# Splitting the broadcast rows, rotating the TensorE loop and reordering the start of a fused two-layer kernel

## The chip, the cores and the metric

One core of one Trainium2 chip. The metric is the device time of one launch in microseconds. The kernel before was timed in three runs, and a fourth execution was profiled.

## The reference, cut to what matters

There are 8 batches of 512 tokens with 256 features, and one condition vector of 128 numbers per batch. The first layer mixes heads within each token, the second is a low-rank adapter; both have weights that depend on the condition.

```python
style = s @ aff_w.T + aff_b                       # per batch, k and o each
demod = rsqrt(sum((w * style) ** 2, axis=2) + EPS)
kx = (x @ (w * style * demod).T + b)              # B, N, 16 heads, 16
A = softmax(einsum('bnhd,bnjd->bnhj', kx, kx) / 4)
att = einsum('bnhj,bnjd->bnhd', A, kx)
x = x + modulated_linear(att, s, o_aff_w, o_aff_b, o_w, o_b)
w_down = down_project * (s @ down_gamma) + s @ down_beta
w_up = up_project * (s @ up_gamma) + s @ up_beta
x = x + (relu(x @ w_down) @ w_up + x)
```

## The kernel before, in words

Everything is float32. The five engines run hand-written programs that meet at semaphores; the order in each program is fixed by hand. Tokens of a batch are held in two halves b (NB = 2) of two tiles u (NU = 2) each.

TensorE (`_(pe)`, L272 to L519). First it writes the identity into the PSUM banks of `ps_proj` with `set_written_bits` (L288, eight transposes of 128 columns) and runs four more in `keep_busy(4)` (L283). Then come `styles`, `demodulation_sums`, `first_row(0)`, `first_row(1)` (L306: each spreads the key demodulation of one batch over all partitions), `project(0, 0)` and `project(0, 1)` (L326: the keys of the two halves of batch 0) and `condition_rows` (L314: the adapter's per-batch rows). A batch e then passes through `scores(e)` (L338, 128 small products in two halves), `transpose_probs(e)` (L357), `attend(e)` (L367, 128 small products), `transpose_att(e)` (L385), `output_projection(e)` (L396), `adapter_down(e)` and `adapter_up(e)` (L449, L460). Batches 1 to 6 run in a hardware loop of three turns with two batches each (L503); `step(e)` (L485) interleaves batch e with the output side of batch e-1 and the projection of e+1. `transpose_att(0)` stands straight ahead of the loop, `scores(7)` and the rest of batch 7 straight behind it. All other engines' programs are written out batch by batch.

VectorE (`_(dve)`, L724). It computes styles, key weights (`key_weights`, L744), the transposed keys (`keys`, L758), one of four copies of them for batches 0 and 1 (`last_key_copy`, L770), the values (L781), the softmax's maxima and differences (`softmax_shift`, L789), the row sums, the transposed attention (L815), the normalisation (L821) and the two residuals. At its start both styles and the bit masks stand ahead of `demodulation(0)`, and `key_weights(1)` stands ahead of `demodulation(1)` and of the first keys.

ScalarE (`_(act)`, L521). It takes square roots, exponentials, seeds `ps_proj` with the bias (`seed_bias`, L551), makes `xb` (`residual_input`, L588), spreads keys into the block-diagonal `key_k` (`spread_keys`, L597: four copies per half, three for batches 0 and 1) and moves the transposes out of PSUM. GpSimd (`_(pool)`, L678) masks the keys into `key_q` (`place_queries`, L705, two products per half) and makes the adapter's weights (`adapter_weights`, L689).

SyncE issues the transfers in one fixed order (L205 to L270): x of batches 0 and 1, the four placements of the values of batch 0 (`place_values`, L223), then, once the eight rows of per-batch numbers have been written to DRAM, `load_rows` of batches 2 and 0 (L215), which spreads one row of 896 numbers over all 128 partitions; then x of batch 2, `load_rows(1)`, the values of batch 1, and so on. A row holds the adapter's gammas and betas and, in columns 128 to 383 (`DM_K`), the key demodulation that `key_weights(e)` needs for e of 2 and more. There are four row buffers (`AHEAD`).

Of the kernel before, what the change touches and what calls it, by code (L numbers as in the profile page):

```python
# [5 lines left out]
ALU = mybir.AluOpType  # L6
ACT = mybir.ActivationFunctionType
AX = mybir.AxisListType
# [13 lines left out]
AHEAD = 4  # L22
# [11 lines left out]
DG, DB, DM_K, UG, UB = 0, HID, 2 * HID, F + 2 * HID, 2 * F + 2 * HID  # L34
# [38 lines left out]
def build(nc, x, style_in, wT_in, k_b, adapter_in, out):  # L73
    ctx = ExitStack()
    with ctx:
# [34 lines left out]
        row_bc = [sb(f"row_bc{i}", ROWS) for i in range(AHEAD)]  # L110
# [38 lines left out]
        rows_in = [sem(f"rows_in{i}") for i in range(AHEAD)]  # L149
# [32 lines left out]
        last_key_k_ready = sem("last_key_k_ready")  # L182
# [22 lines left out]
        @block.sync  # L205
        def _(sp):

            def load_x(e):
                if e >= 2:

                    sp.wait_ge(proj_mm, after(e - 2, 2, 2))
                    sp.wait_ge(xb_ready, after(e - 2, 1, 1))
                sp.dma_start(xT[e % 2][:, :, :], x[e]).then_inc(x_in[e % 2], 16)

            def load_rows(e):  # L215
                if e >= AHEAD:
# [36 lines left out]
            sp.wait_ge(rows_stored, 16)  # L253
            load_rows(2)
            load_rows(0)
            for e in range(B + 1):
                if 1 <= e and e + 2 < B:
                    load_rows(e + 2)
                if e + 2 < B:
                    load_x(e + 2)  # L260
                if e == 1:
                    load_rows(1)
                if e + 1 < B:
                    place_values(e + 1)
                if 1 <= e < B:
                    store_out(e - 1)
            for u in range(NU):
                store_last(B - 1, u)
            for parity in range(2):
                sp.wait_ge(out_free[parity], 32 * (B // 2))  # L270

        @block.tensor  # L272
        def _(pe):
# [9 lines left out]
            def keep_busy(n):  # L283

                for i in range(n):
                    nc.tensor.transpose(ps_scores[:, 0].rearrange("p q a h -> p (q a h)")[:, 0:P], ident[:, :], ident[:, :])
# [27 lines left out]
            def condition_rows():  # L314

                pe.wait_ge(adapter_in_sb, 16)
                pe.wait_ge(root_ready, 2)
                nc.tensor.matmul(ps_adapter[0:B, 0, :], condT, cond_w[:, 2 * HID:COND_COLS],
                                 start=True, stop=True).then_inc(cond_mm, 1)
                nc.tensor.matmul(ps_adapter[0:B, 1, 0:2 * HID], condT, cond_w[:, 0:2 * HID], start=True, stop=True)  # L320
# [17 lines left out]
            def scores(e):  # L338

                for b in range(NB):  # L340
                    pe.wait_ge(key_q_ready, after(e, 2, b + 1))
                    pe.wait_ge(key_k_ready, after(e, 2, b + 1))
                    if not isinstance(e, Batch) and e == 0:
                        pe.wait_ge(last_key_k_ready, b + 1)
# [129 lines left out]
            keep_busy(4)  # L474
# [4 lines left out]
            first_row(1)  # L479
            demodulation_sums(1)  # L480
            project(0, 0)
            project(0, 1)
            condition_rows()

            def step(e):  # L485
                scores(e)
# [7 lines left out]
                adapter_up(e + -1)  # L494

# [4 lines left out]
            attend(0)  # L500
            transpose_att(0)
            pe.wait_ge(last_key_k_ready, 4)
# [3 lines left out]
            scores(B - 1)  # L506
# [15 lines left out]
        def _(act):  # L522
# [74 lines left out]
            def spread_keys(e, b):  # L597
# [4 lines left out]
                for a in range(NA if e >= 2 else NA - 1):  # L602
# [43 lines left out]
            residual_input(0)  # L646
# [32 lines left out]
        def _(pool):  # L679
# [9 lines left out]
            def adapter_weights(e):  # L689

                bc = row_bc[e % AHEAD]
                if e == 0:
                    pool.wait_ge(adapter_in_sb, 16)
                pool.wait_ge(rows_in[e % AHEAD], dma_done(e, AHEAD))
                if e >= 2:
                    pool.wait_ge(up_mm, after(e - 2, 2, 2))
                gamma, beta = (bc[:, c:c + HID].unsqueeze(1).to_broadcast([P, KC, HID]) for c in (DG, DB))
                nc.gpsimd.tensor_tensor(w_down[e % 2][:, :, :], down, gamma, ALU.mult)
                nc.gpsimd.tensor_tensor(w_up[e % 2][:, :], up, bc[:, UG:UG + F], ALU.mult).then_inc(pool_step, 1)
                pool.wait_ge(pool_step, after(e, 1, 1))  # L700
                nc.gpsimd.tensor_tensor(w_down[e % 2][:, :, :], w_down[e % 2][:, :, :], beta, ALU.add)
                nc.gpsimd.tensor_tensor(w_up[e % 2][:, :], w_up[e % 2][:, :], bc[:, UB:UB + F],
                                        ALU.add).then_inc(adapter_ready, 1)

            def place_queries(e, b):  # L705
# [4 lines left out]
                for u in range(NU):  # L710
# [14 lines left out]
        def _(dve):  # L725

            for ko in range(2):
# [7 lines left out]
            dve.wait_ge(ident_ready, 1)  # L735
            nc.vector.tensor_reduce(bit_mask[:, :], ident[:, :].rearrange("p (x v j) -> p v x j", v=2, j=16),
                                    AX.XY, ALU.add).then_inc(masks_ready, 1)
# [6 lines left out]
            def key_weights(e):  # L744
# [4 lines left out]
                else:  # L749
                    dve.wait_ge(rows_in[e % AHEAD], dma_done(e, AHEAD))  # L750
                    dve.wait_ge(proj_mm, after(e - 2, 2, 2))
                    row = row_bc[e % AHEAD][:, DM_K:DM_K + F]
# [5 lines left out]
            def keys(e, b):  # L758

                dve.wait_ge(proj_mm, after(e, 2, b + 1))  # L760
                if e >= 1:

                    dve.wait_ge(key_q_ready, after(e - 1, 2, b + 1))
                    if e <= 2:
                        dve.wait_ge(last_key_k_ready, after(e - 1, 2, b + 1))
# [4 lines left out]
            def last_key_copy(e, b):  # L770
# [6 lines left out]
                a = NA - 1  # L777
                part = slice(a * 32, (a + 1) * 32)
                nc.vector.tensor_copy(key_k[part, b, a], keyT[part, b]).then_inc(last_key_k_ready, 1)
# [119 lines left out]
            last_key_copy(1, 0)  # L899
            row_sums(0)  # L900
            keys(1, 1)
            last_key_copy(1, 1)
# [75 lines left out]
```

## Time and profile before

| what | us |
|---|---|
| median of three runs | 158.46 |
| lowest and highest | 157.68 and 158.89 |
| the profiled execution's own time | 159.6 |
| span of the profiled execution | 157.8 |

The span runs from the first to the last instruction of the core; the execution's own time has 1.8 us around it. The profile page gives the busy time of each engine: PE is TensorE's matrix products and PEld its weight loads.
### The profile page before, as it was taken

To read this page: it belongs to the slowest core of one execution; us is meant where nothing else is said; L and a number is where in the kernel's file an instruction comes from. 1 tells how busy PE (TensorE), PEld (TensorE's weight loads), DVE (VectorE), ACT (ScalarE), POOL (GpSimd) and SP (SyncE) were. 2 spreads that over 40 slices of the span, in tenths; PEclk is the share of its full clock that TensorE was granted. 3 is DMA by queue.
4 is the path that set the end of the run, shared out by engine and by line. 5 is a ranking of instruction groups with operands and counts; after the bars stand their busy time and mean duration, and the time that the engine had idled before them with its cause. 6 is when DMAs were issued, how large, how long until landed. Compare 5 with 4: busy or idle time off the path is not lost.

```text
span 157.8 us, 5976 instructions
## 1 busy us (share of the span) xinstructions
PE 140.2 (89%) x2570; PEld 103.9 (66%) x2570; DVE 115.8 (73%) x183; ACT 108.5 (69%) x184; POOL 61.7 (39%) x73
## 2 busy tenths in 40 slices
PE   6779989808999999999999999999999998986970
PEld 6678757707568756876787487848785877554840
DVE  0032297991778999799989998988999796666641
ACT  3146579945387969986988698979897987490210
POOL 8910462770005650574058204911590259400000
PEclk9999999995999999999999999999999999999997
DMA  5950006838144067229613950484054005400304
GB/s 129 291 213 0 0 15 130 229 141 209 45 130 132 17 174 244 88 45 255 170 46 66 262 185 3 96 245 175 2 117 151 0 0 111 161 4 4 133 0 133
DMA packets 7664, 17.95 MB, mean 114 GB/s; under 512 B 1112, under 2 KB 2264, under 8 KB 7648
## 3 DMA queue, kind: packets, MB, share of 16 engines
q1 hardware_dynamic: 7216, 16.69, 37.2%
q10 hardware_dynamic: 432, 1.05, 1.7%
q8 instruction: 10, 0.16, 0.4%
q14 instruction: 6, 0.05, 0.1%
HBM read 9.31 MB, written 4.22 MB: 86 GB/s over the span
## 4 chain that ended last, share of the span: by engine, by line
PE 83%; DVE 5%; issue 5%; DMA 2%; ACT 1%; DVEq 0%; ACTq 0%
PE ps_proj L334 19%; PE ps_att L401 16%; PE ps_scores L351 11%; PE ps_att L378 10%; PE ps_att L393 5%; PE ps_scores L362 5%; PE ps_adapter L456 5%; PE ps_adapter L467 4%; DMA style_sb<-in_style 2%; PE ps_att L423 2%; PE ps_adapter L302 2%; DVE att L818 2%; PE ps_att L310 1%; ACT probs L565 1%; PE ps_att L279 1%
## 5 line engine op out<-in xcount | busy, mean ns | idle before, releaser
L711 POOL TENSOR_TENSOR key_q<-keyT,bit_mask 128x512 f32<-128x512 f32 x32 | 33.5, 1068 | 72.2 <-DVE keyT L767 72.2
L604 ACT ACTIVATE key_k<-keyT 32x512 f32<-32x512 f32 x60 | 37.7, 628 | 5.5 <-DVE keyT L767 4.8
L334 PE MATMUL ps_proj<-w_k,xT 128*128 128x256 f32 x128 | 33.7, 412 | 0.0
L334 PEld LDWEIGHTS ps_proj<-w_k,xT 128*128 128x128 f32 x128 | 25.2, 206 | 4.0
L401 PE MATMUL ps_att<-attT,w_o 128*128 128x512 f32 x56 | 25.8, 604 | 0.1
L573 ACT ACTIVATE probsT<-ps_scores,bit_mask 128x512 f32<-128x512 f32 x32 | 19.3, 681 | 1.9 <-PE ps_scores L362 1.9
L351 PE MATMUL ps_scores<-key_k,key_q 128*32 128x64 f32 x1024 | 18.2, 224 | 1.5 <-issue 0.8
L351 PEld LDWEIGHTS ps_scores<-key_k,key_q 128*32 128x32 f32 x1024 | 16.2, 111 | 4.7 <-issue 3.7
L378 PE MATMUL ps_att<-val_k,probsT 128*32 128x64 f32 x1024 | 16.7, 219 | 1.8 <-issue 1.8
L378 PEld LDWEIGHTS ps_att<-val_k,probsT 128*32 128x32 f32 x1024 | 15.2, 108 | 4.8 <-issue 4.7
L565 ACT ACTIVATE probs<-probs 128x512 f32<-128x512 f32 x16 | 10.1, 629 | 10.6 <-DVE probs L797 10.6
L401 PEld LDWEIGHTS ps_att<-attT,w_o 128*128 128x128 f32 x56 | 10.1, 189 | 10.9 <-issue 10.6
L818 DVE STREAM_TRANSPOSE att<-ps_att 128x512 f32<-128x512 f32 x16 | 10.6, 697 | 7.3 <-PE ps_att L378 7.3
L767 DVE STREAM_TRANSPOSE keyT<-ps_proj 128x512 f32<-128x512 f32 x16 | 11.2, 702 | 5.5 <-PE ps_proj L334 5.1
L793 DVE TENSOR_REDUCE row_max<-ps_scores 128x32 f32<-128x512 f32 x16 | 10.9, 683 | 4.3 <-PE ps_scores L351 4.0
L843 DVE SCALAR_TENSOR_TENSOR x1T<-ps_att,demod,xb 128x512 f32<-128x512 f32 x14 | 10.5, 750 | 4.2 <-PE ps_att L401 4.2
L393 PE MATMUL ps_att<-ident,att_n 128*128 128x128 f32 x56 | 8.5, 301 | 5.0 <-issue 5.0
L393 PEld LDWEIGHTS ps_att<-ident,att_n 128*128 128x128 f32 x56 | 6.7, 153 | 7.5 <-issue 7.5
L797 DVE TENSOR_TENSOR probs<-ps_scores,row_max 128x512 f32<-128x512 f32 x16 | 11.1, 691 | 0.5
L754 DVE SCALAR_TENSOR_TENSOR w_k<-wT,style,row_bc 128x256 f32<-128x256 f32 x12 | 10.9, 950 | 0.0
L612 ACT ACTIVATE attT<-ps_att 128x512 f32<-128x512 f32 x14 | 7.7, 599 | 4.2 <-PE ps_att L393 4.0
L594 ACT ACTIVATE xb<-xT,adapter_sb 128x512 f32<-128x512 f32 x16 | 10.6, 712 | 0.0
(78 smaller groups left out, 185.4 us busy)
## 6 DMA issues: line engine op xcount, KB each, us to landing
xT<-in_x SPq DMA_DIRECT2D x8, 512.0 KB, 3.6
val_k<-val SPq DMA_DIRECT2D x32, 128.0 KB, 2.4
out<-out_sb SPq DMA_DIRECT2D x16, 256.0 KB, 2.6
row_bc<-batch_rows SPq DMA_DIRECT2D x8, 448.0 KB, 4.8
adapter_sb<-in_adapter ACTq DMA_DIRECT2D x1, 513.0 KB, 8.4
wT<-in_wT ACTq DMA_DIRECT2D x2, 256.0 KB, 4.9
style_sb<-in_style SPq DMA_DIRECT2D x1, 262.0 KB, 3.9
k_bias<-in_k_b SPq DMA_DIRECT2D x1, 128.0 KB, 5.2
```

What stands on the lines that cost most here:

```text
L334: last = nc.tensor.matmul(ps_proj[:, b, u * F:(u + 1) * F], xT[e % 2][:, k, t * P:(t + 1) * P], w_k[e % 2][:, k, :], start=False, stop=(k ...
L351: last = nc.tensor.matmul(ps_scores[c * SLOTS:(c + 1) * SLOTS, b, q].rearrange("p a j -> p (a j)"), key_q[:, b, r].rearrange("p u h -> p ( ...
L378: last = nc.tensor.matmul(ps_att[c * SLOTS:(c + 1) * SLOTS, u, q * KEYS:(q + 1) * KEYS], probsT[:, q, c, u].rearrange("p b h -> p (b h)"), ...
L393: last = nc.tensor.transpose(dst, src.rearrange("p d h -> p (d h)"), ident[:, :])
L401: last = nc.tensor.matmul(ps_att[:, m, :], w_o[e % 2][:, k, m * P:(m + 1) * P], attT[:, k, :], start=(k == 0), stop=(k == KC - 1))
L565: nc.scalar.activation(part, part, ACT.Exp, scale=D ** -0.5).then_inc(exps_ready, 1)
L573: last = nc.scalar.activation(probsT[:, half * QH:(half + 1) * QH, :, :, b, :].rearrange("p q c u h -> p (q c u) h"), ps_scores[:, half].r ...
L604: last = nc.scalar.activation(key_k[part, b, a], keyT[part, b], ACT.Copy)
L711: last = nc.gpsimd.tensor_tensor(key_q[:, b, :, u, :].rearrange("p r (x l) -> p x r l", l=PAIRS), keyT[:, b], bit_mask[:, u:u + 1].unsquee ...
L767: nc.vector.transpose(keyT[:, b].rearrange("p x r l -> p x l r"), ps_proj[:, b, :].rearrange("p (u h d) -> p h u d", u=NU, h=H)).then_inc( ...
L797: nc.vector.tensor_tensor(probs[:, :, :, b, :].rearrange("p q a j -> p (q a) j"), score, row_max[:, b].unsqueeze(2).to_broadcast([P, NQ * ...
L818: nc.vector.transpose(att[:, :, u].rearrange("p b d h -> p d b h"), ps_att[:, u, :].rearrange("p (q a d) -> p d a q", q=NQ, a=NA)).then_in ...
```

## The change

- A broadcast row is split in two buffers and two loads: `key_row_bc` (the 256 key demodulations, first in the row now) and `row_bc` (the other 640 numbers); two buffers of each.
- SyncE's order: x of batch 2 is loaded ahead of the values of batch 0; after the rows are in DRAM come `load_key_row(2)`, `place_values(1)` and only then `load_rows(0)`.
- In TensorE's program `scores(e + 1)` moves from the head of `step(e + 1)` to the end of `step(e)`. `scores(1)` now stands ahead of `transpose_att(0)`, before the loop, and `scores(7)` is inside the loop.
- `set_written_bits` is two ordinary products of 512 columns; `keep_busy` is gone. `first_row(1)` moves behind `project(0, 0)`.
- VectorE's start: `demodulation(0)` follows the first style at once, `key_weights(1)` stands behind the first keys. For batch 0 VectorE makes the second of two key masks (`second_queries`) and two of four key copies.
- ScalarE makes `output_weights(0)` and `xb` of batch 0 earlier, and two key copies per half of batch 0 where it made three. GpSimd makes one mask per half of batch 0 where it made two.

```diff
-DG, DB, DM_K, UG, UB = 0, HID, 2 * HID, F + 2 * HID, 2 * F + 2 * HID
+DM_K, DG, DB, UG, UB = 0, F, F + HID, F + 2 * HID, 2 * F + 2 * HID
...
             def load_rows(e):
-                if e >= AHEAD:
-
-                    sp.wait_ge(wk_ready, after(e - AHEAD, 1, 1))
-                    sp.wait_ge(adapter_ready, after(e - AHEAD, 1, 1))
-                sp.dma_start(row_bc[e % AHEAD][:, :],
-                             rows_dram[e:e + 1, :].to_broadcast([P, ROWS])).then_inc(rows_in[e % AHEAD], 16)
+                if e >= 2:
+                    sp.wait_ge(adapter_ready, after(e - 2, 1, 1))
+                sp.dma_start(row_bc[e % 2][:, :],
+                             rows_dram[e:e + 1, F:ROWS].to_broadcast([P, ROWS - F])).then_inc(rows_in[e % 2], 16)
+
+            def load_key_row(e):
+                if e >= 4:
+                    sp.wait_ge(wk_ready, after(e - 2, 1, 1))
+                sp.dma_start(key_row_bc[e % 2][:, :],
+                             rows_dram[e:e + 1, 0:F].to_broadcast([P, F])).then_inc(key_row_in[e % 2], 16)
...
             load_x(1)
+            load_x(2)
             place_values(0)
...
-            load_rows(2)
+            load_key_row(2)
+            place_values(1)
             load_rows(0)
-            for e in range(B + 1):
-                if 1 <= e and e + 2 < B:
-                    load_rows(e + 2)
+            for e in range(1, B):
                 if e + 2 < B:
+                    load_key_row(e + 2)
                     load_x(e + 2)
-                if e == 1:
-                    load_rows(1)
+                load_rows(e)
                 if e + 1 < B:
                     place_values(e + 1)
-                if 1 <= e < B:
-                    store_out(e - 1)
+                store_out(e - 1)
...
             def set_written_bits():
 
                 for b in range(NB):
-                    for t in range(4):
-                        last = nc.tensor.matmul(ps_proj[:, b, t * P:(t + 1) * P], ident[:, :], ident[:, :],
-                                                is_transpose=True, start=(t == 0), stop=(t == 3), skip_group_check=True)
+                    last = nc.tensor.matmul(ps_proj[:, b, :].rearrange("p (t j) -> p t j", t=4), ident[:, :],
+                                            ident[:, :].unsqueeze(1).to_broadcast([P, 4, P]), start=True, stop=True)
...
             set_written_bits()
-            keep_busy(4)
             styles(0)
             demodulation_sums(0)
             styles(1)
             first_row(0)
-            first_row(1)
             demodulation_sums(1)
             project(0, 0)
+            first_row(1)
             project(0, 1)
...
             def step(e):
-                scores(e)
                 output_projection(e + -1)
...
                 adapter_up(e + -1)
+                scores(e + 1)
...
             attend(0)
+            scores(1)
             transpose_att(0)
-            pe.wait_ge(last_key_k_ready, 4)
             with pe.Fori(0, (B - 2) // 2) as pair:
                 for offset in (1, 2):
                     step(Batch(pair, offset))
-            scores(B - 1)
...
-                for a in range(NA if e >= 2 else NA - 1):
+                for a in range(NA if e >= 2 else 2 + e):
...
             demodulation_root(0)
             squares(1)
             seed_bias(0)
+            output_weights(0)
             demodulation_root(1)
             nc.scalar.activation(warm_table[:, :], eps_bias[:, 0:1], ACT.Exp)
-            output_weights(0)
+            act.wait_ge(adapter_in_sb, 16)
+            residual_input(0)
...
-                for u in range(NU):
+                for u in range(NU if e >= 1 else 1):
...
+            def second_queries(b):
+
+                dve.wait_ge(keyT_ready, b + 1)
+                nc.vector.tensor_tensor(key_q[:, b, :, 1, :].rearrange("p r (x l) -> p x r l", l=PAIRS), keyT[:, b],
+                                        bit_mask[:, 1:2].unsqueeze(2).unsqueeze(3).to_broadcast([P, HP, NR, PAIRS]),
+                                        ALU.mult).then_inc(dve_key_q_ready, 1)
...
+            styles(0)
             demodulation(0)
+            styles(1)
+            masks()
             dve.wait_ge(wk_in, 16)
             key_weights(0)
-            key_weights(1)
             demodulation(1)
             for b in range(NB):
                 keys(0, b)
-                last_key_copy(0, b)
+                second_queries(b)
+                last_key_copies(0, b)
+                if b == 0:
+                    key_weights(1)
```

## Rows read from the trace of the kernel before

**Rows 1.** The profile page, busy time of the engines, share of the span, instructions.
```profile
PE 140.2 (89%) x2570; PEld 103.9 (66%) x2570; DVE 115.8 (73%) x183; ACT 108.5 (69%) x184; POOL 61.7 (39%) x73
```
**Rows 2.** Chain of waits, steady batches: start us, us, what.
```profile
70.00 2.13 PE ps_scores L351 x128
...
85.34 2.00 PE ps_scores L351 x127
```
**Rows 3.** Chain of waits, batch 0 up to the first output projection.
```profile
11.81 1.51 PE ps_adapter L302 x8
13.32 6.39 PE ps_proj L334 x16
...
27.30 1.73 PE ps_proj L334 x8
29.02 1.56 PE ps_att L378 x88
...
32.73 0.69 DVE att_n L830
33.42 2.60 issue
36.02 1.97 PE ps_att L393 x8
...
41.25 3.63 PE ps_att L401 x8
```
**Rows 4.** Stretches: us, busy of PE, PEld, DVE, ACT, POOL, clock, DMA share, GB/s.
```profile
31.00:33.40 2.40, 0.00 (x0) 0.00 (x0) 2.37 (x5) 2.35 (x4) 1.69 (x3) 1.00 0.80 297
33.40:36.00 2.60, 0.00 (x0) 0.00 (x0) 2.60 (x5) 0.00 (x0) 2.32 (x4) 1.00 0.13 32
36.00:39.40 3.40, 3.38 (x64) 3.06 (x68) 0.08 (x1) 1.95 (x3) 0.00 (x0) 0.50 0.89 220
```
**Rows 5.** DMA view, 24 to 33 us: queues (packets, MB, share) and issues.
```profile
q1 hardware_dynamic: 602, 1.86, 75.7%
...
row_bc<-batch_rows SPq DMA_DIRECT2D x2, 448.0 KB, 4.8
```
**Rows 6.** DMA view, 33 to 35 us.
```profile
q8 instruction: 1, 0.02, 3.0%
```
**Rows 7.** DMA view, 66 to 131 us: all queues that moved anything.
```profile
q1 hardware_dynamic: 2784, 7.15, 39.0%
q14 instruction: 3, 0.02, 0.1%
```
**Rows 8.** Chain of waits, behind the loop.
```profile
133.18 0.51 issue
...
141.34 1.82 issue
```
**Rows 9.** Timeline of the start: start us, us, engine, line, operation.
```profile
1.52 1.97 PE L292 MATMUL ps_proj<-ident 128*128 128x128 f32 x8 [1.52 <-POOL ident L682]
...
4.68 1.02 PE L279 MATMUL ps_att<-style_sb 128*128 128x8 f32 x4 [0.34 <-DMA style_sb<-in_style]
...
8.09 0.27 ACT L539 ACTIVATE demod<-ps_adapter,eps_bias 128x16 f32<-128x16 f32 x1 [2.59 <-PE ps_adapter L302]
...
9.74 2.08 PE L310 MATMUL ps_att<-ident,demod 128*128 128x128 f32 x8 [0.83 <-DVE demod L742]
...
16.97 0.72 DVE L767 STREAM_TRANSPOSE keyT<-ps_proj 128x512 f32<-128x512 f32 x1 [3.06 <-PE ps_proj L334]
...
19.75 0.72 DVE L767 STREAM_TRANSPOSE keyT<-ps_proj 128x512 f32<-128x512 f32 x1 [1.60 <-PE ps_proj L334]
```
**Rows 10.** Groups of instructions by line: busy us, mean ns.
```profile
L830 DVE TENSOR_TENSOR att_n<-att,inv_tok 128x512 f32<-128x512 f32 x14 | 9.5, 719 | 0.2
...
L779 DVE COPY key_k<-keyT 32x512 f32<-32x512 f32 x4 | 1.7, 424 | 0.1
L754 DVE SCALAR_TENSOR_TENSOR w_k<-wT,style,ps_att 128x256 f32<-128x256 f32 x4 | 1.7, 474 | 1.4 <-PE ps_att L310 1.4
```

More of the change, by code:

```diff
@@ L109, in build @@
         xb = [sb(f"xb{i}", KC, N) for i in range(2)]
-        row_bc = [sb(f"row_bc{i}", ROWS) for i in range(AHEAD)]
+        key_row_bc = [sb(f"key_row_bc{i}", F) for i in range(2)]
+        row_bc = [sb(f"row_bc{i}", ROWS - F) for i in range(2)]
         w_k = [sb(f"w_k{i}", KC, F) for i in range(2)]
@@ L148, in build @@
         x_in = [sem(f"x_in{i}") for i in range(2)]
-        rows_in = [sem(f"rows_in{i}") for i in range(AHEAD)]
+        key_row_in = [sem(f"key_row_in{i}") for i in range(2)]
+        rows_in = [sem(f"rows_in{i}") for i in range(2)]
         out_free = [sem(f"out_free{i}") for i in range(2)]
@@ L181, in build @@
         key_k_ready = sem("key_k_ready")
-        last_key_k_ready = sem("last_key_k_ready")
+        dve_key_k_ready = sem("dve_key_k_ready")
+        dve_key_q_ready = sem("dve_key_q_ready")
         val_ready = sem("val_ready")
@@ L319, in condition_rows @@
                                  start=True, stop=True).then_inc(cond_mm, 1)
-                nc.tensor.matmul(ps_adapter[0:B, 1, 0:2 * HID], condT, cond_w[:, 0:2 * HID], start=True, stop=True)
+                nc.tensor.matmul(ps_adapter[0:B, 1, DG:DG + 2 * HID], condT, cond_w[:, 0:2 * HID], start=True, stop=True)
                 for m in range(KC):
@@ L342, in scores @@
                     pe.wait_ge(key_k_ready, after(e, 2, b + 1))
+                    if not isinstance(e, Batch):
+                        pe.wait_ge(dve_key_k_ready, after(e, 2, b + 1))
                     if not isinstance(e, Batch) and e == 0:
-                        pe.wait_ge(last_key_k_ready, b + 1)
+                        pe.wait_ge(dve_key_q_ready, b + 1)
                     if e >= 1:
@@ L689, in adapter_weights @@
             def adapter_weights(e):
-                bc = row_bc[e % AHEAD]
+                bc = row_bc[e % 2]
                 if e == 0:
                     pool.wait_ge(adapter_in_sb, 16)
-                pool.wait_ge(rows_in[e % AHEAD], dma_done(e, AHEAD))
+                pool.wait_ge(rows_in[e % 2], dma_done(e, 2))
                 if e >= 2:
                     pool.wait_ge(up_mm, after(e - 2, 2, 2))
-                gamma, beta = (bc[:, c:c + HID].unsqueeze(1).to_broadcast([P, KC, HID]) for c in (DG, DB))
+                gamma, beta = (bc[:, c:c + HID].unsqueeze(1).to_broadcast([P, KC, HID]) for c in (DG - F, DB - F))
                 nc.gpsimd.tensor_tensor(w_down[e % 2][:, :, :], down, gamma, ALU.mult)
-                nc.gpsimd.tensor_tensor(w_up[e % 2][:, :], up, bc[:, UG:UG + F], ALU.mult).then_inc(pool_step, 1)
+                nc.gpsimd.tensor_tensor(w_up[e % 2][:, :], up, bc[:, UG - F:UG], ALU.mult).then_inc(pool_step, 1)
                 pool.wait_ge(pool_step, after(e, 1, 1))
                 nc.gpsimd.tensor_tensor(w_down[e % 2][:, :, :], w_down[e % 2][:, :, :], beta, ALU.add)
-                nc.gpsimd.tensor_tensor(w_up[e % 2][:, :], w_up[e % 2][:, :], bc[:, UB:UB + F],
+                nc.gpsimd.tensor_tensor(w_up[e % 2][:, :], w_up[e % 2][:, :], bc[:, UB - F:UB],
                                         ALU.add).then_inc(adapter_ready, 1)
@@ L725, in _, with styles @@
         def _(dve):
-            for ko in range(2):
+            def styles(ko):
                 dve.wait_ge(style_mm, ko + 1)
@@ L733, in _, with masks @@
                 nc.vector.tensor_tensor(style_sq[:, ko], style[:, ko], style[:, ko], ALU.mult).then_inc(style_sq_ready, 1)
-            dve.wait_ge(ident_ready, 1)
-            nc.vector.tensor_reduce(bit_mask[:, :], ident[:, :].rearrange("p (x v j) -> p v x j", v=2, j=16),
-                                    AX.XY, ALU.add).then_inc(masks_ready, 1)
+            def masks():
+                dve.wait_ge(ident_ready, 1)
+                nc.vector.tensor_reduce(bit_mask[:, :], ident[:, :].rearrange("p (x v j) -> p v x j", v=2, j=16),
+                                        AX.XY, ALU.add).then_inc(masks_ready, 1)
             def demodulation(ko):
@@ L749, in key_weights @@
                 else:
-                    dve.wait_ge(rows_in[e % AHEAD], dma_done(e, AHEAD))
+                    dve.wait_ge(key_row_in[e % 2], dma_done(e - 2, 2))
                     dve.wait_ge(proj_mm, after(e - 2, 2, 2))
-                    row = row_bc[e % AHEAD][:, DM_K:DM_K + F]
+                    row = key_row_bc[e % 2][:, :]
                 for k in range(KC):
@@ L764, in keys @@
                     if e <= 2:
-                        dve.wait_ge(last_key_k_ready, after(e - 1, 2, b + 1))
+                        dve.wait_ge(dve_key_k_ready, after(e - 1, 2, b + 1))
                     dve.wait_ge(key_k_ready, after(e - 1, 2, b + 1))
@@ L768, in keys, with last_key_copies @@
                                     ps_proj[:, b, :].rearrange("p (u h d) -> p h u d", u=NU, h=H)).then_inc(keyT_ready, 1)
[L770 removed]
+            def second_queries(b):
[3 more added lines that the diff above has]
+                                        ALU.mult).then_inc(dve_key_q_ready, 1)
+            def last_key_copies(e, b):
                 dve.wait_ge(keyT_ready, after(e, 2, b + 1))
@@ L776, in last_key_copy @@
                     dve.wait_ge(keys_zero, 1)
-                a = NA - 1
-                part = slice(a * 32, (a + 1) * 32)
-                nc.vector.tensor_copy(key_k[part, b, a], keyT[part, b]).then_inc(last_key_k_ready, 1)
+                for a in range(2 + e, NA):
+                    part = slice(a * 32, (a + 1) * 32)
+                    last = nc.vector.tensor_copy(key_k[part, b, a], keyT[part, b])
+                last.then_inc(dve_key_k_ready, 1)
             def values(e):
@@ L898, in _ @@
             keys(1, 0)
-            last_key_copy(1, 0)
+            last_key_copies(1, 0)
             row_sums(0)
             keys(1, 1)
-            last_key_copy(1, 1)
+            last_key_copies(1, 1)
             for u in range(NU):
```

5 lines of the change are left out of this document (removed).

## The prediction, made before the change was run

> **What bounds the kernel now.** I read the page's busy times first, then the chain of waits from end to end, then the stretches in which the chain has a gap, with the DMA view of the same stretches. The page gives PE 140.2 of 157.8 us [rows 1], so one asks where the other 17 are. In the chain a steady batch is PE alone: the scores of batch 3 start at 70.00, those of batch 4 at 85.34 [rows 2]. That is 15.3 us a batch with nothing between, and six such batches are nearly 92 us in which only less TensorE work would help. The change takes none out there. It moves the scores within the same cycle, so each steady batch keeps its 15.3 us.
>
> What is left is the start and the end. From the start to the first output projection at 41.25 [rows 3] the chain goes through the first projection, which runs 16 passes in 6.39 us, 0.40 us each, where a later one takes 8 in 1.73, 0.22 each [rows 3]: the first runs at the lower of TensorE's two levels (1.2 GHz), the later one at the upper (2.4). Between 31.0 and 36.0 TensorE does nothing [rows 4]. For the first half of that the normalisation is not done; its first half ends at 32.73 and its second at 33.42, yet the transposes begin at 36.02 [rows 3]. In that time one instruction block arrives: the only packet on queue 8 that moves from 24 to 35 us comes after 33 [rows 5, 6], behind 1.86 MB of broadcast rows, x and values. TensorE was waiting for its own code. It then restarts at half clock for 3.4 us [rows 4]. Behind the loop two like gaps stand, 0.51 and 1.82 us [rows 8].
>
> **The change part by part.** All sums are against the profiled execution: span 157.8, own time 159.6. That is 1.1 above the median of the runs; I forecast on the profiled time and keep the 1.1 as doubt.
>
> *Start, up to the second keys at 19.75 [rows 9].* The dense first products are four passes of 512 columns in place of 12 of 128. At the low level 256 columns take 0.40, so 512 take 0.80 (estimates from rows 3), 3.2 in all from 1.52: done near 4.9 with the drain, where the first style product started at 4.68. Cost 0.3. In return the reciprocal of the key demodulation no longer waits for the second style and the masks: its root is done at 8.36 and the row product starts at 9.74 [rows 9]. PE is still held by the second style's product until about 9.3, so the gain is 0.4 net of the 0.3. The second row product, half of 2.08 [rows 9], moves behind the first projection: another 1.04. The first projection, now at 13.32, starts near 11.85 and the first keys (16.97) come near 15.5. But now VectorE has more between the first and the second keys: the keys 0.72, a second mask (nearest row the normalisation, 0.72 for 512 elements from SBUF), two copies of 0.42, two key weights of 0.47 [rows 9, 10], 3.2 together and some 0.1 of gaps. So the second keys are at 18.8 at the earliest, and at 19.4 if the projection stays slow throughout: 0.4 to 0.9 gained of the 1.47.
>
> The rest hangs on the clock. If the dense products raise it and the level holds through the first style and its sums only (1.02 for the style, and sums of the cost of the second's 1.51 [rows 3, 9], halved), 1.3 to 1.45 more: second keys at 17.4. If they don't, 19.1; if it holds throughout, 15.3 (below). I take 17.75, nearest to the first: **-2.0**, with ends of -4.45 and 0.
>
> *From the second keys to the first output projection, now 41.25 - 19.75 = 21.5 us.* VectorE has 0.72 + 0.42 more after the second keys, so values, bias, projection of batch 1 and `attend(0)` come up to 1.15 later, counted from the keys: attend starts 10.4 behind them, not 9.3 (29.02 [rows 3]), and ends at 12.4. `xb` of batch 0 leaves ScalarE's chain, which keeps the keys of batch 1 ready by 14.5, no later. Now the scores of batch 1 can run in what was the gap. What holds them is the code: blocks are fetched one at a time, and the one that came at 33 to 35 was held by the broadcast rows (a 448 KB row load took 4.8 to land [rows 5]). With x early, a short key row, and the rest of the row behind the values, nothing large moves then. An unhindered fetch shows as at most 1.82 of idle time behind work that covered part of it [rows 8], the hindered one as 3.3 (32.73 to 36.02 [rows 3]). I take about 3.1 from its request, early in attend, to its use: scores from 13.6 to 15.6 (2.0 each, rows 2). The move adds 256 instructions, one block as it seems, ahead of the transposes, so I expect a second, shorter wait in or behind them, until 16.8; their rest and the move out of PSUM take 1.1. Output projection at 17.9: **-3.6**. Ends: -5.0 with no wait for code, -1.25 with the full old wait.
>
> What these engines do next is not late: the adapter's row of batch 0 is loaded behind the values of batch 1 in SP's queue. There the new wait of `load_rows` holds back x of batches 4 and on only through adapters that are two batches old, and the row lands with some 2 us to spare before `adapter_down(0)`; GpSimd's next masks wait for keys anyway. If that cover were gone, the price is one landing of 4.8 less the 2, once.
>
> *Loop.* Scores now stand at the loop's turn. Small products leave TensorE's sequencer little work queued to hide the jump; today the turn in front of the scores shows 2.13 against 2.00 [rows 2], 0.13. Bounds: 0 (hidden) and 0.51, the smallest code gap [rows 8]. I take 0.3 for each of three turns: **+0.9**.
>
> *Code of the loop's tail.* The 0.51 gap sat in the scores behind the loop; these scores are inside now, so the gap moves to the first turn, and the block is asked for a little later against the work: I take 1.0 there, **+0.5** net (ends -0.5 and +1.3). The 1.82 gap in the last attend stays. The tail from there is the same code.
>
> Sum: -2.0 - 3.6 + 0.9 + 0.5 = -4.2; 159.6 - 4.2 = 155.4.
>
> **The rivals.** *One: the dense products raise the clock and it stays up.* Then styles, sums, row product and projection all run at the upper level. The root, the bias seed and x's load leave the projection no earlier than about 9.8 (my estimate from the chain, styles 1.0 and sums 1.5 halved); eight passes of 0.22 and VectorE's 3.3 put the second keys at 15.3: -4.45 in place of -2.0, 159.6 - 4.45 - 3.6 + 1.4 = 153.0. For it: before, PE did transposes from 1.52 and was at the low level still at 13.32, with 8-column products between. Against it: these 8-column products remain, and they did not raise the clock before; they may well not hold it. "TensorE: Matmul & The Clock Gate" of the Trainium skill, Part 4, says that transposes in transpose mode don't count as busy for the clock in the same way; by that the ordinary products would raise it where the transposes did not, as this rival has it. The trace agrees that the transposes at the start did not raise it.
>
> *Two: the wait for code stays where it is.* The fetch was late for its own reasons, not for the rows in front of it, and the transposes wait as before. Then scores run early but nothing behind them does: -1.25 there, -1.0 in the start, +1.4: 158.7. For it: the same kind of gap stands at 141.34 with nothing else moving. Against it: that one is 1.82 and this 3.3.
>
> *Three, slower: code at the loop's turn.* With the scores at its end, the loop ends just inside a further block. If the turn has to fetch a block each time, three turns cost 1.82 to 3.3 each, 2.6 on the middle: +7.8 in place of the 0.9: 162.3. It decides from 1.7 a turn on, where the gains of 5.1 net are eaten. Against it: from 66 to 131 us, with the loop turning, queue 8 moved nothing [rows 7], so a body of this length is kept. "Runtime: NRT & Kernel Launch" of the Trainium skill, Instruction fetch mechanics, says that a taken branch to a block that isn't held forces a fetch before work goes on; the trace agrees so far as no fetch came with the jump here, the target being held.
>
> **How the numbers follow.** Chances: forecast 0.58 (its own range 153.5 to 157.2), rival one 0.20, two 0.14, three 0.08. The ends of the terms added up give 149.8 to 161; both ends at once are unlikely, and leaving a tenth on each side gives 151.5 to 158.5. One per cent, 1.6 us, is about what a measurement can tell here: faster is below 156.9, slower above 160.0. Faster takes rival one and nearly all of the forecast, 0.76; same is rival two and the forecast's upper edge, 0.16; slower 0.08.
>
> **What would show it.** In the profile after: second keys near 17.8; the scores of batch 1 ahead of the transposes of batch 0; no stretch of 5 us without PE and no half clock near it; output projection near 35.6; steady batches of 15.3 with some 0.3 more at each turn; a gap in scores in the first turn; the 1.8 gap in the last attend. Wrong it would be if a steady batch is not 15.3, if queue 8 moves in each turn, or if the transposes of batch 0 still wait 2.6 us behind the normalisation.

## The result, and the profile after

The changed kernel takes 157.83 us (median of 14 runs, 156.34 to 162.17), the kernel before beside it 159.43 (157.51 to 160.44). The ratio is 0.9886 with a 95% interval of 0.9842 to 0.993: 1.1% faster. The forecast had 4.2 us less; 1.6 came. The sign held and so did the wide range (151.5 to 158.5). The size did not: the time lies above the forecast's own range (153.5 to 157.2) and in the band that the prediction calls the same (156.9 to 160.0).

The profile read here is a second execution of the changed kernel (own time 158.66, span 156.9, against 159.6 and 157.8 before), as the first, at 162.17, lay above all its other runs. The page's busy times, for [rows 1]:

```profile
PE 141.1 (90%) x2562; PEld 102.0 (65%) x2562; DVE 118.7 (76%) x187; ACT 107.3 (68%) x182; POOL 60.1 (38%) x71
```

The chain of waits, for [rows 2, 3, 8, 9] (start us, us, what):

```profile
23.23 3.75 PE ps_proj L333 x8
...
30.81 1.96 PE ps_att L379 x116
...
35.96 0.68 issue
...
37.87 3.70 PE ps_att L402 x8
...
45.67 2.67 issue
...
49.01 2.87 PE ps_proj L333 x8
51.88 1.70 PE ps_adapter L457 x8
...
57.71 3.67 PE ps_att L402 x8
...
104.20 0.24 issue
...
135.18 3.67 PE ps_att L402 x8
...
140.78 1.74 PE ps_att L379 x89
142.52 0.02 issue
```

The chain of the kernel before at the same marks:

```profile
41.25 3.63 PE ps_att L401 x8
...
56.50 3.67 PE ps_att L401 x8
```

Read by marks, in us, before against after (the output projection of batch 6 starts at 134.10 in the chain before, at 135.18 after):

| stretch | before | after | change | forecast |
|---|---|---|---|---|
| start to the second keys (19.75; 17.45 in the timeline) | 19.75 | 17.45 | -2.3 | -2.0 |
| second keys to first output projection | 21.5 | 20.4 | -1.1 | -3.6 |
| first to second output projection | 15.25 | 19.84 | +4.6 | 0 |
| second to that of batch 6 | 77.6 | 77.5 | -0.1 | +1.4 |
| from there to the end | 23.7 | 21.7 | -2.0 | 0 |
| sum | 157.8 | 156.9 | -0.9 | -4.2 |

The 2.60 us of [rows 3] in front of the transposes of batch 0 are down to 0.68. But some 10 us further on, in `attend` of batch 1, a gap of 2.67 stands where the chain before had none. The output projection is 3.4 us earlier than before at its first turn, and 1.2 later at its second.

*What opens the gap of 2.67.* SyncE's timeline (start us, us, engine, line, operation; the key row and x of batch 3 stand between the last two), and windows of the chip (us, busy of PE, PEld, DVE, ACT, POOL, granted clock, DMA share, GB/s):

```profile
36.35 2.43 SPq L238 DMA_DIRECT2D val_k<-val  x4
38.83 0.58 SPq L220 DMA_DIRECT2D row_bc<-batch_rows  x1
...
42.08 0.43 SPq L220 DMA_DIRECT2D row_bc<-batch_rows  x1
```
```profile
42.00:45.60 3.60, 3.60 (x109) 3.02 (x106) 2.94 (x5) 2.98 (x5) 2.28 (x5) 1.00 0.97 204
45.60:48.30 2.70, 0.07 (x8) 0.00 (x0) 0.72 (x1) 2.64 (x6) 2.04 (x3) 1.00 0.25 97
49.80:53.20 3.40, 3.40 (x14) 1.86 (x12) 2.58 (x5) 0.00 (x0) 0.49 (x1) 0.50 0.02 5
```

And the DMA view from 42 to 45.9 us, then from 45.9 to 47.2 (queue, packets, MB, share):

```profile
q1 hardware_dynamic: 351, 0.85, 96.4%
```
```profile
q8 instruction: 1, 0.02, 4.7%
```

Behind the four placements of the values, four loads follow one another: row 0, the key row and x of batch 3, and row 1. The DMA engines are then 97% busy, queue 8, which brings the instruction blocks, moves nothing until 46, and TensorE's next block comes only when the bulk is through. TensorE stands for 2.7 us, and from 49.8, 1.5 after it restarts, its clock is granted at 0.50 (the lower of its two levels) for 3.4 us: the projection there takes 2.87 and the adapter's first products 1.70, in later batches 1.92 and 1.01. This is the collision of [rows 5, 6], one batch later.

*What eats the gain before the first output projection.* Timelines of VectorE and GpSimd:

```profile
15.05 1.58 DVE L789 COPY key_k<-keyT 32x512 f32<-32x512 f32 x2
...
17.45 0.71 DVE L770 STREAM_TRANSPOSE keyT<-ps_proj 128x512 f32<-128x512 f32 x1
18.20 0.93 DVE L776 TENSOR_TENSOR key_q<-keyT,bit_mask 128x512 f32<-128x512 f32 x1
19.15 1.53 DVE L789 COPY key_k<-keyT 32x512 f32<-32x512 f32 x2
20.71 1.32 DVE L797 STREAM_TRANSPOSE val<-ps_proj 128x512 f32<-128x512 f32 x2
```
```profile
14.44 1.47 POOL L711 TENSOR_TENSOR key_q<-keyT,bit_mask 128x512 f32<-128x512 f32 x1 [6.04 <-DVE keyT L770]
```

Two copies together take 1.58 and 1.53 where 0.84 was reckoned, 0.42 each; the chain splits the first pair into 1.15 and 0.42. The slow one, 15.05 to 16.20, ends 0.29 behind GpSimd's mask (14.44 + 1.47 = 15.91); the slow one of the second pair ends 0.28 behind the second mask. And the first mask, beside VectorE's, takes 1.47 where a mask takes 1.07 on the mean before. "SBUF — State Buffer" of the Trainium skill, Who interferes with whom, says that a VectorE copy in a two-port mode and GpSimd exclude each other for a whole instruction, and that a VectorE operation with two SBUF inputs contends with GpSimd's reads. The trace agrees in both: 0.73 of wait in the copy, 0.40 more on the mask. The order counts too. In the kernel before, one copy stood right behind the keys, started 0.12 ahead of the two masks and took its 0.42; now VectorE's own mask stands in front of the copies, and GpSimd's is already running when they start. The timeline before:

```profile
17.72 0.42 DVE L779 COPY key_k<-keyT 32x512 f32<-32x512 f32 x1
...
17.84 2.20 POOL L711 TENSOR_TENSOR key_q<-keyT,bit_mask 128x512 f32<-128x512 f32 x2 [9.44 <-DVE keyT L767]
```

The values start 3.26 us behind the second keys, 1.21 before. Meanwhile TensorE runs short of work and its clock falls:

```profile
15.80:22.40 6.60, 4.68 (x139) 2.88 (x137) 6.45 (x11) 1.61 (x3) 1.84 (x2) 1.00 0.26 82
22.60:29.20 6.60, 5.97 (x18) 5.08 (x19) 4.09 (x7) 4.01 (x9) 1.38 (x2) 0.50 0.44 102
```

So the projection at 23.23 takes 3.75, more than twice the 1.73 of [rows 3]. The fall does not come with every execution of this start: with the scores at the head of a step (below), the shares being the same, the clock stays up here.

### The profile page after: what moved, and what is told of

It reads as the page before. It is cut to its first block, busy times and chain, and to the rows that moved or that the text cites. A ratio compares the mean times of both kernels' runs of the same rounds, so it can differ in the third digit from the quotient of the medians.

```text
span 160.4 us, 5970 instructions
## 1 busy us (share of the span) xinstructions
PE 143.4 (89%) x2562; PEld 104.0 (65%) x2562; DVE 118.9 (74%) x187; ACT 107.3 (67%) x182; POOL 59.9 (37%) x71
## 4 chain that ended last, share of the span: by engine, by line
PE 84%; issue 6%; DVE 5%; ACT 1%; DVEq 0%; POOL 0%; POOLq 0%
PE ps_proj L333 20%; PE ps_att L402 16%; PE ps_att L379 10%; PE ps_scores L352 9%; PE ps_adapter L457 5%; PE ps_adapter L468 5%; PE ps_att L394 5%; PE ps_scores L363 4%; PE ps_proj L291 2%; PE ps_att L424 2%; PE ps_adapter L301 2%; DVE key_k L789 2%; DVE keyT L770 1%; DVE val L797 1%; PE ps_att L309 1%
## 5 line engine op out<-in xcount | busy, mean ns | idle before, releaser
L711 POOL TENSOR_TENSOR key_q<-keyT,bit_mask 128x512 f32<-128x512 f32 x30 | 32.1, 1089 | 69.3 <-DVE keyT L770 69.3
L603 ACT ACTIVATE key_k<-keyT 32x512 f32<-32x512 f32 x58 | 36.5, 629 | 7.3 <-DVE keyT L770 6.6
L333 PE MATMUL ps_proj<-w_k,xT 128*128 128x256 f32 x128 | 36.9, 439 | 1.2 <-ACT ps_proj L558 1.2
L333 PEld LDWEIGHTS ps_proj<-w_k,xT 128*128 128x128 f32 x128 | 27.0, 222 | 5.8 <-issue 1.5
L379 PE MATMUL ps_att<-val_k,probsT 128*32 128x64 f32 x1024 | 17.3, 221 | 4.7 <-issue 4.7
L352 PE MATMUL ps_scores<-key_k,key_q 128*32 128x64 f32 x1024 | 17.5, 219 | 2.2 <-DVE key_k L789 1.4
L797 DVE STREAM_TRANSPOSE val<-ps_proj 128x512 f32<-128x512 f32 x16 | 10.2, 678 | 0.0
L757 DVE SCALAR_TENSOR_TENSOR w_k<-wT,style,key_row_bc 128x256 f32<-128x256 f32 x12 | 10.3, 893 | 0.0
L363 PEld LDWEIGHTS ps_scores<-ident,probs 128*128 128x128 f32 x64 | 7.4, 141 | 4.0 <-issue 2.1
L698 POOL TENSOR_TENSOR w_down<-adapter_sb,row_bc 128x128 f32<-128x128 f32 x8 | 4.6, 580 | 14.3 <-DMA row_bc<-batch_rows 14.3
```

Of the source, the lines that this page charges most:

```text
L333: last = nc.tensor.matmul(ps_proj[:, b, u * F:(u + 1) * F], xT[e % 2][:, k, t * P:(t + 1) * P], w_k[e % 2][:, k, :], start=False, stop=(k ...
L352: last = nc.tensor.matmul(ps_scores[c * SLOTS:(c + 1) * SLOTS, b, q].rearrange("p a j -> p (a j)"), key_q[:, b, r].rearrange("p u h -> p ( ...
L363: last = nc.tensor.transpose(ps_scores[:, half].rearrange("p q a h -> p (q a h)")[:, i * P:(i + 1) * P], probs[:, half * QH + i].rearrange ...
L379: last = nc.tensor.matmul(ps_att[c * SLOTS:(c + 1) * SLOTS, u, q * KEYS:(q + 1) * KEYS], probsT[:, q, c, u].rearrange("p b h -> p (b h)"), ...
L603: last = nc.scalar.activation(key_k[part, b, a], keyT[part, b], ACT.Copy)
L711: last = nc.gpsimd.tensor_tensor(key_q[:, b, :, u, :].rearrange("p r (x l) -> p x r l", l=PAIRS), keyT[:, b], bit_mask[:, u:u + 1].unsquee ...
```

## The experiments

**The changed kernel once more** (no edit).

> The changed kernel once more, for a second profile. Held-block theory (TensorE's next instruction block queues behind SyncE's transfers of rows and x): a gap of 2 to 3 us in attend of batch 1 again, with a block landing just ahead of its end and the DMA engines 90% busy before it. Chance theory (that gap belonged to one execution): no gap over 1 us there. Time 156 to 158 by the first if the clock does not fall behind the gap, 160 or more if it does.

157.25 us (156.46 to 159.37), ratio 0.9875 (0.9754 to 0.9997). The result and the gap in `attend` of batch 1 repeat: 2.67 here, 2.95 in the first execution. The gap in the last `attend` does not: 1.74 there, 0.02 here. The expectation had 160 or more if the clock falls behind the gap; it fell, and this execution took 158.66.

**The bulk held back.**
```diff
+                if e == 1:
+                    sp.wait_ge(att_mm, after(1, 2, 2))
                 if e + 2 < B:
                     load_key_row(e + 2)
```

> SyncE issues key row 3, x of batch 3 and rows 1 only when attend of batch 1 is done; all else as in the changed kernel. Held-block theory: the gap in attend of batch 1 shrinks from 2.9 to under 1.5 us and the clock does not fall there, so 1.5 to 5 us less than the changed kernel. Alignment theory (the block is only asked for late because the code in front of it moved by some ten instructions): the gap stays at 2.5 to 3, same time within 1 us.

154.75 us (153.92 to 156.04), ratio 0.9794 (0.9677 to 0.9911), 2.5 below the changed kernel; its slowest run is faster than the fastest of the changed kernel beside it (156.46). Chain, and the DMA view from 42 to 44 us:

```profile
45.00 0.20 issue
45.20 0.66 PE ps_att L381 x29
45.86 1.93 PE ps_proj L335 x8
47.79 1.01 PE ps_adapter L459 x8
```
```profile
q8 instruction: 1, 0.02, 3.0%
```

The block comes at once when nothing stands ahead of it: 0.20 us in place of 2.67, and the projection and the adapter behind it keep their 1.93 and 1.01. The transfers ahead of the block are the cause.

**The scores back at the head of a step,** the rest of the change kept.
```diff
 def step(e):
+    scores(e)
...
-    scores(e + 1)
```

> The changed kernel with the scores back at the head of the step (the rotation undone), rows split and start as changed. If the rotation is what filled the gap before the first output projection: that projection 2 to 4 us later than with it, time 2 to 4 us above the changed kernel, unless the later gap in attend of batch 1 goes away with it, when the two are within 1.5 us. If the rotation is worth nothing because the loop's turns take it back: within 0.5 us.

158.84 us (157.59 to 162.27), ratio 0.9974 (0.9922 to 1.0026): 1.6 slower than the changed kernel (the two intervals overlap) and the same as before. Gaps of 1.41 in the scores, 1.90 in `attend` of batch 1 and 1.47 in the last `attend` stand in its chain. The first output projection starts at 39.56, 1.7 later than with the rotation, where 2 to 4 were expected. Counted from the second keys, which come at 19.87 here, it starts 19.7 behind them, against 20.4: the rotation does not shorten this stretch here.

**The rows in one load,** four buffers and SyncE's order of before, the rest of the change kept.
```diff
-sp.dma_start(key_row_bc[e % 2][:, :], rows_dram[e:e + 1, 0:F]...)
-sp.dma_start(row_bc[e % 2][:, :], rows_dram[e:e + 1, F:ROWS]...)
+sp.dma_start(row_bc[e % AHEAD][:, :], rows_dram[e:e + 1, :]...)
```

> The changed kernel with whole rows in four buffers and SyncE's order of before (x of batch 2 behind rows 2 and 0); TensorE, VectorE, ScalarE as changed. Held-block theory: the block that holds the scores of batch 1 waits behind 1.4 MB again and TensorE idles 2 to 4 us in these scores, where the changed kernel idles 0.8; first output projection 2 to 4 us later. If the row split only moves bytes: first output projection within 1 us.

160.78 us (159.34 to 161.93), ratio 1.0125 (0.9955 to 1.0295). Chain, and the DMA view from 29 to 34 us:

```profile
33.28 3.12 issue
```
```profile
q1 hardware_dynamic: 344, 1.13, 73.6%
```

The old collision is back in its old place, 33.28 where [rows 3] have 33.42, now in the scores. The split of the rows, with the order of loads that goes with it, is what frees that place; without them the rest of the change gains nothing.

**The shares of batch 0 as before,** on the kernel with the bulk held back: three copies for ScalarE, two masks for GpSimd, one copy for VectorE per half.
```diff
-for a in range(NA if e >= 2 else 2 + e):
+for a in range(NA if e >= 2 else NA - 1):
...
-for u in range(NU if e >= 1 else 1):
+for u in range(NU):
...
-for a in range(2 + e, NA):
+for a in range(NA - 1, NA):
...
-second_queries(b)
```

> On the kernel bulk_after_attend: batch 0's key masks and copies are made as in the kernel before (GpSimd both masks, ScalarE three copies, VectorE one). VectorE theory (the moved copies, 0.8 us each beside GpSimd where 0.42 was reckoned, put the values, the bias of batch 1 and all behind them late): projection of batch 1 starts 1 us or more earlier behind the second keys (5.4 us now), 1 to 2 us less time. Rival (GpSimd's and ScalarE's chains are as long): the second half of the scores of batch 0 waits for GpSimd instead, same time within 0.7 us.

151.77 us (150.67 to 154.46), ratio 0.953 (0.9486 to 0.9574): 3.0 below the same kernel with the new shares, where 1 to 2 were expected. The profiled execution took 154.46. VectorE's timeline and the chain:

```profile
18.10 0.72 DVE L770 STREAM_TRANSPOSE keyT<-ps_proj 128x512 f32<-128x512 f32 x1 [0.65 <-PE ps_proj L335]
...
19.31 1.32 DVE L797 STREAM_TRANSPOSE val<-ps_proj 128x512 f32<-128x512 f32 x2
```
```profile
25.64 1.73 PE ps_proj L335 x8
27.37 1.96 PE ps_att L379 x111
29.32 0.22 issue
...
29.86 0.82 issue
...
33.43 1.10 issue
...
35.66 5.40 PE ps_att L402 x8
```

The keys come later than with the new shares (18.10), the values 1.21 behind them as before, the projection runs in 1.73, and `attend` starts 9.3 us behind the keys. The output projection stands 17.6 behind the keys; the forecast had 17.9. It now pays 2.1 us of waits for code there, and runs itself for 3.4 of its 5.40 us at half clock.

**The same shares on the changed kernel alone.**

> The changed kernel with batch 0's masks and copies shared as before, SyncE's order as changed. If the VectorE shares and the held block are two separate losses: first output projection about 17.6 us behind the second keys (20.4 in the changed kernel), a gap of 2 us or more in attend of batch 1 still there, time near 154.5. If one hides the other: no better than the changed kernel, 157.

154.64 us (152.37 to 156.09), ratio 0.9668 (0.9577 to 0.976). The gap in `attend` of batch 1 is still there:

```profile
42.98 2.62 issue
```

The first output projection starts 16.7 us behind the second keys (35.12 against 18.39), where 17.6 were expected. So the two losses are separate and nearly add up: 157.25, 154.75 with one undone, 154.64 with the other, 151.77 with both (2.5 + 2.6 = 5.1 of the 5.5). The kernel before, timed beside each of these, gave 158.8 to 159.3.

**Work for TensorE in the idle stretch,** on the kernel with the bulk held back: one 512-column product of no use behind each half of the scores of batch 0.
```diff
 last.then_inc(scores_mm, 1)
+if not isinstance(e, Batch) and e == 0:
+    pe.wait_ge(wk_ready, 2)
+    nc.tensor.matmul(ps_att[:, b, :]..., ident[:, :], ..., start=True, stop=True)
```

> On bulk_after_attend: one product of 512 columns (0.9 us, result unused) behind each half of the scores of batch 0, where TensorE waits 2.5 and 1.2 us. Clock theory (the idle stretch behind the second keys lets the clock fall at 22 to 24 us, and the projection of batch 1 then takes 3.6 us where it takes 1.7): no fall there, that projection at 1.7 to 2.0, 1.5 to 2.5 us less time. Rival (the fall is hidden, since VectorE sets the time up to the scores of batch 1): the projection is faster but the first output projection starts within 0.7 us of 37.2, same time.

155.71 us (154.03 to 156.72), ratio 0.9766 (0.971 to 0.9823), no better than the 154.75 without it. The projection of batch 1 no longer runs at half clock, but the clock falls later:

```profile
33.60 1.30 issue
...
36.62 5.37 PE ps_att L408 x8
```

The output projection starts at 36.62, at 37.20 without the added products: half clock in the start was not the loss by itself. Raising it alone brings the output projection 0.6 forward, and the fall behind the gap of 1.30 takes that back.

**Both, shares of before and the added products.**

> On bulk_after_attend: both, the shares of before and the filler products. VectorE and clock theory together: 2 to 4 us less than bulk_after_attend, first output projection 33 to 35 us. If the two work on the same wait: no better than the better one alone.

154.17 us (153.63 to 156.31), ratio 0.9693 (0.9656 to 0.973): the added products cost 2.4 us on top of the better kernel.

**The first products of before,** transposes of 128 columns, on the kernel with the bulk held back.
```diff
-nc.tensor.matmul(ps_proj[:, b, :]..., ident[:, :], ident...broadcast(4), ...)
+for t in range(4): nc.tensor.matmul(ps_proj[:, b, t*P:(t+1)*P], ident, ident, is_transpose=True, ...)
...
+for i in range(4): nc.tensor.transpose(ps_scores[:, 0]..., ident[:, :], ident[:, :])
```

> On bulk_after_attend: the start with eight and four transposes in place of the two dense products. If the dense products raise the clock early: no rise before 12 us here, first keys 1 to 2 us later (13.3 to 14 us with them), and 0.5 to 2 us more time. If the early rise is of no use: first keys within 0.5 us, same time.

155.74 us (154.09 to 156.73), ratio 0.9769 (0.9707 to 0.9831), against 0.9794 (0.9677 to 0.9911) with the dense ones: no difference that can be told. Its windows:

```profile
4.70:8.00 3.30, 2.32 (x17) 2.14 (x18) 0.83 (x6) 1.45 (x4) 3.30 (x2) 1.00 0.94 342
8.10:14.00 5.90, 5.90 (x22) 5.18 (x21) 1.26 (x5) 4.60 (x8) 0.30 (x1) 0.50 0.31 128
```

Here too the clock rises early, with the transposes, and falls again. The dense products are not needed for the early rise. Whether they make it come more often is not shown: it came in five of eleven profiled executions with them, and in one of two with the transposes.

**The scores back at the head, on the best kernel** (shares of before, bulk held back).

> On shares_of_before (bulk transfers behind attend, shares of before): the rotation undone. If the rotation is worth what was forecast, once its two losses are gone: first output projection 2 to 3 us later, time 1.5 to 3 us above 151.8. If the rotation only trades a gap for another: within 0.7 us of 151.8.

155.73 us (153.48 to 156.74), ratio 0.9737 (0.9646 to 0.9828), 4.0 above the best. VectorE's timeline and the chain:

```profile
18.09 0.72 DVE L771 STREAM_TRANSPOSE keyT<-ps_proj 128x512 f32<-128x512 f32 x1 [0.65 <-PE ps_proj L335]
```
```profile
31.30 1.17 PE ps_att L394 x8
...
34.56 1.13 issue
...
35.99 3.63 PE ps_att L402 x8
...
43.78 1.29 issue
...
137.32 2.02 issue
```

With the other two losses gone the rotation is worth more, but not where it was expected. The first output projection starts 17.9 us behind the second keys, against 17.6 with the rotation, not 2 to 3 later. With the scores at the head the transposes of batch 0 no longer wait for code: the split of the rows and SyncE's order are enough for that. With the rotation, TensorE runs the scores while the normalisation is not done, but pays 2.1 us of waits for code; here it pays 1.1.

What the rotation gains lies at the end. From the output projection of batch 6 to the end the profiled execution takes 25.0 us here (129.96 to 155.0), and 21.7 with the rotation (130.98 to 152.7): the gap of 2.02 and the clock's fall behind it. These two executions took 156.74 and 154.46, so 2.3 of the 4.0 are seen; the rest is open.

A gap of 1.29 stands in `attend` of batch 1, with the bulk held back and nothing but instruction blocks on the DMA queues from 42 to 45.2 us. The block moves at 42.37, just behind the start of this `attend` (42.22); in the run with the bulk held back it moves at 42.77, ahead of the start (43.50). So the bulk is not the whole price of a block: it also counts how far ahead of its use it is fetched.

**Added products around the scores of batch 1, on the best kernel:** one of 512 columns ahead of `scores(1)` and one behind it.

> On shares_of_before: two dense products with unused results, one ahead of the scores of batch 1 and one ahead of the transposes of batch 0, where TensorE waits 1.0 and 1.1 us for code. If the clock's fall at 37 us comes of these gaps: no fall there, first output projection 3.7 us long in place of 5.4, 1 to 1.7 us less time. If the products only push the code back: the same gaps behind them, same time or 1 us more.

153.35 us (149.67 to 154.17), ratio 0.9666 (0.9627 to 0.9704), against 0.953. Its profiled execution, at 151.6, shows the output projection at 34.38 in 3.70 us, with no fall of the clock; over the runs no gain stands. What the other executions did there is open.

The best version is thus the changed kernel with the shares of batch 0 as before and the bulk held back until `attend` of batch 1 is done: 151.77 us, 4.7% below the kernel before and 5.5 us below the changed one.

## Why the prediction was right or wrong

**The start: -2.3 against -2.0, in part by luck.** The execution read here had the early clock and lost it at 8.9, within the styles and sums, as the value taken supposed. The first execution had no early clock, and its second keys come at 19.25, only 0.5 earlier than before; the prediction's two cases were 17.4 and 19.1. The dense products take 3.78, not the 3.2 reckoned. And they are not needed for the early clock, as the transposes of before raised it too: the rule that rival one quotes did not hold in that run, and the run decides. Rival one fell: no profiled execution kept the early level up to the keys.

**Second keys to first output projection: -1.1 against -3.6. The first step that failed is "VectorE has 0.72 + 0.42 more after the second keys", 1.15 in all.** It measured 2.05 (3.26 against 1.21), as the copies wait for GpSimd's mask (1.53 for two, not 0.84) and the mask takes 0.93. And it was reckoned as a delay alone: with TensorE busy 4.68 of 6.60 us while it waited, the projection behind ran at half clock, 2.0 more. Attend starts 13.4 behind the keys, not 10.4. In the two profiled executions with the same shares and no fall there (scores at the head; added products) it starts 10.9 behind them: about 0.5 of this miss is the delay, and 2.5 go with the clock. The waits for code behind it were even less than reckoned (0.27 and 0.68 us).

With the shares undone the stretch is 17.6 us, near the forecast's 17.9. That agreement is luck as to the mechanism: "Now the scores of batch 1 can run in what was the gap" is not what brings it, as with the scores back at the head of a step the stretch is 17.9 as well. The split and SyncE's order took the wait of 2.6 away. The scores do run in the idle time, but 2.1 us of waits for code take that gain back.

**The second step that failed, and the larger: "Nothing large moves then", and "What these engines do next is not late": both missed what comes next.** The split clears the transfers from one block's fetch and puts row 0 and row 1 behind the values of batch 1, where they and x of batch 3 meet the next one. The sum has nothing for it; it cost 4.6 us between the first and second output projection, with the clock's fall behind it. The prediction looked at the fetch that was late before, and not at which block is asked for next.

**The loop and its tail: -0.1 against +1.4, and -2.0 against 0.** Neither gain was foreseen. Together they make up for 3.5 of the 7.1 us missed in the two stretches above, so that the time still fell in the wide range is luck. The turns show gaps of 0.31 and 0.24, near the 0.3 taken. The 0.51 gap of [rows 8] is gone; it did not move into a turn of 1.0. And the gap of 1.82 did not stay: from 100 to 110 us queue 8 brings one block, as the loop's last turn starts, long ahead of its use, and none is waited for in the last `attend`. It is not certain to: the first execution still had 1.74 there. In the profiles of kernels with the scores at the end of the loop body that gap stands in one of ten, with the scores at the head in three of three; the best kernel with and without the rotation differs by it. Why the block is asked for early was not tested.

**Rival three, slower by a fetch in each turn,** fell: no turn in this execution shows a gap above 0.31. **Rival two, the wait for code stays,** came near in size (158.7) for another reason: the wait left its place and came back a batch later. Its -1.25 for the stretch and its time fit, its mechanism does not, as the transposes wait 0.68 and the held bulk gives 2.5 us back.

## What to carry to other kernels

A transfer moved out of the way of one instruction fetch can land in the way of another, as it did here: list the fetches along the whole order and look at what each DMA queue has in flight at each. A share of work moved to another engine is to be priced with the other engines running: two that read the same data side by side may take turns, and the engine that waits for them may lose its clock as well. Undo parts singly and together, and compare stretches and not only totals: here the part that was credited with the gain, the rotation, did not bring it where it was forecast, and paid at the other end of the kernel. Most of the change's parts were worth 7 us together, and two losses hid all but 1.6 of it.

## What was not expected of the hardware

A 32x512 copy on VectorE took 0.42 us when it started ahead of a GpSimd mask, and 1.15 when the mask was already running; the mask, beside VectorE's own, took 1.47 for 1.07. TensorE's clock rose at 4.6 to 6.0 us in six of the twelve profiled executions of changed kernels (five with the dense products, one with the transposes) and fell again at 8 to 9.4; in the other six it rose at 16 to 18. In the second execution of the changed kernel, one of the six with the early rise, the first keys came at 13.57, before at 16.97. A block (10 packets of queue 8 carry 0.16 MB in the page, 16 KB each) that found the DMA engines free cost TensorE 0.20 us of idle time in `attend` of batch 1 in one kernel and 1.29 in another, where it was fetched later; behind 0.85 MB of rows, values and x it cost 2.67.
